# A graph layer on one core: four instead of eight units of a round take one tile's source columns by small copies

### What is the reference?

```python
h_nodes = _mlp2(x, node_W1, node_b1, node_W2, node_b2)
h_edges = _mlp2(edge_attr, edge_W1, edge_b1, edge_W2, edge_b2)
msg_in = jnp.concatenate([h_nodes[dst], h_nodes[src], h_edges], axis=-1)
msgs = _mlp2(msg_in, msg_W1, msg_b1, msg_W2, msg_b2)          # silu(h @ W1 + b1) @ W2 + b2
agg_sum = jax.ops.segment_sum(msgs, dst, num_segments=num_nodes)
counts = jax.ops.segment_sum(jnp.ones(...), dst, num_segments=num_nodes)
agg = agg_sum / jnp.maximum(counts, 1.0)[:, None]
upd = _mlp2(jnp.concatenate([x, agg], axis=-1), upd_W1, upd_b1, upd_W2, upd_b2)
out = x + upd                                                  # then a layer norm
...
x = _layernorm(x + out, axis=-1)
```

### What does the change do?

Four of the eight special units of a round become ordinary ones: GpSimd gathers all five of their tiles, 121 tiles of a round instead of 117, and the copies of a unit go from 18 or 19 to 9 or 10 on VectorE and from 22 or 23 to 11 or 12 on ScalarE. `LOAD`, the length of a unit's list of addresses, follows.

```diff
-SPECIAL = [1, 4, 7, 10, 13, 16, 19, 22]
+SPECIAL = [4, 10, 16, 22]
 COLS = dict(vector=58, scalar=70)
 COLBUF = 4
 LEADIN = 4
 HALF_AT = 13
 LIST_AT = (21, 8)
-LOAD = dict(vector=20, scalar=24)
+LOAD = dict(vector=12, scalar=12)
```

### What did one profiled run look like?

The page is one execution under the profiler, slowest core; times in us unless marked ns, Lnnn a source line. Parts: engine busy times, 40 slices in busy tenths (PEclk is TensorE's granted clock), DMA queues, the critical chain, the costliest instruction groups (busy, mean ns, idle before and its releaser), DMA issues.

```text
span 4604.6 us, 77916 instructions
## 1 busy us (share of the span) xinstructions
PE 3147.8 (68%) x16024; PEld 2453.6 (53%) x16024; DVE 2405.8 (52%) x15010; ACT 2377.8 (52%) x16028; POOL 2812.1 (61%) x2948
## 2 busy tenths in 40 slices
PE   3676676776667776767667666776666766676765
PEld 2555555555555555555555555555555555555554
DVE  3445455455455455554554554554554545545556
ACT  2555555555555555555555555555555555555554
POOL 5566666666666666666666666666666666666662
PEclk6666667667666666666676676666766666666676
DMA  6233333333333333333333333333333333333332
GB/s 180 58 78 75 75 68 79 71 80 73 78 78 66 79 72 75 80 76 75 69 82 71 78 72 78 80 70 68 75 75 80 75 75 72 70 77 80 73 78 45
DMA packets 260407, 352.16 MB, mean 76 GB/s; under 512 B 107803, under 2 KB 194696, under 8 KB 250063
## 3 DMA queue, kind: packets, MB, share of 16 engines
q1 hardware_dynamic: 163340, 245.78, 24.7%
q0 software_dynamic: 94624, 99.25, 11.2%
q10 hardware_dynamic: 1954, 2.07, 0.2%
HBM read 333.90 MB, written 12.93 MB: 75 GB/s over the span
## 4 chain that ended last, share of the span: by engine, by line
issue 25%; DVE 24%; another core or an unknown queue 15%; PE 15%; ACT 14%; DVEq 4%; ACTq 2%; DMA 1%; SPq 0%
DVE colbuf L632 10%; ACT colbuf L632 10%; PE p_pre L686 6%; DVE comb L902 5%; DVEq L617 4%; ACT comb L717 3%; PE p_sum L706 3%; PE p_hid L815 3%; ACTq L617 2%; PE p_pre L692 1%; DVE p_last L985 1%; ACT msg L711 1%; DVE agg L912 1%; DVE stats L995 1%
## 5 line engine op out<-in xcount | busy, mean ns | idle before, releaser
L800 POOL DMA_INDIRECT b_ring<-b_table,src x2925 | 2789.6, 954 | 1694.3 <-issue 739.1
L632 ACT COPY colbuf<-shared 64x4 uint8 x14089 | 1496.2, 190 | 370.4 <-issue 356.4
L706 PE MATMUL p_sum<-hot_ring,msg 128*65 128x64 f32 x6250 | 713.2, 286 | 1264.5 <-ACT msg L711 637.5
L706 PEld LDWEIGHTS p_sum<-hot_ring,msg 128*65 128x65 f32 x6250 | 639.0, 197 | 1581.1 <-DVE agg L912 931.5
L717 ACT ACTIVATE comb<-p_hid,b_e 64x320 f32<-64x320 f32 x1250 | 654.2, 523 | 1599.2 <-remote 712.0
L632 DVE COPY colbuf<-shared 64x4 uint8 x11674 | 1032.8, 187 | 698.2 <-issue 646.2
L686 PE MATMUL p_pre<-wa_ring,comb 128*128 128x64 f32 x6250 | 1194.8, 359 | 51.5 <-issue 51.1
L902 DVE SCALAR_TENSOR_TENSOR comb<-shared,p_const 64x640 f32<-64x640 int32 x625 | 554.2, 887 | 1243.8 <-remote 818.0
L686 PEld LDWEIGHTS p_pre<-wa_ring,comb 128*128 128x128 f32 x6250 | 1137.1, 274 | 49.9 <-issue 48.8
L815 PE MATMUL p_hid<-e_ring,w_e 128*128 128x320 f32 x1250 | 713.8, 665 | 72.9 <-ACT comb L717 33.1
L692 PE MATMUL p_pre<-b_ring,ident 128*128 128x320 f32 (+1 forms) x1250 | 624.1, 594 | 8.2 <-issue 8.1
(11 more groups left out here) (106 smaller groups left out, 590.6 us busy)
## 6 DMA issues: line engine op xcount, KB each, us to landing
e_ring<-in_edgeT SPq DMA_DIRECT2D x250, 320.0 KB
shared<-in_dst_row SPq DMA_DIRECT2D x125, 640.0 KB
b_ring<-b_table,src POOLq DMA_INDIRECT x2925
e_ring<-in_edgeT SPq DMA_DIRECT2D x50, 400.0 KB
shared<-in_dst_row SPq DMA_DIRECT2D x25, 800.0 KB
wa_ring<-a_table SPq DMA_DIRECT2D x625, 16.0 KB
work<-in_xT SPq DMA_DIRECT2D x25, 250.0 KB
work<-in_x SPq DMA_DIRECT2D x25, 250.0 KB
```

Of the source, the lines that this page charges most:

```text
L632: end = copy(colbuf[:, special % COLBUF, at:at + 1].bitcast(U8), of[j])
L706: last = eng.matmul(sums_of(i), msg[:, i % 2, k, :], hot_ring[:, i % HOTS, k, :], start=k == 0, stop=k == TILES - 1)
L800: eng.indirect_dma_start(b_ring[:, b_slot(i), k, :], None, b_table, bass.IndirectOffsetOnAxis(ap=src[:, u * TILES + k:u * TILES + k + 1], ...
```

### What were the times without the change?

| | before |
|---|---|
| time, median of 3 | 4615.08 us |
| time of the profiled execution | 4606.42 us |
| its span | 4604.6 us |
| mean granted TensorE clock | 0.665 |
| TensorE matmul busy | 3147.8 us (68%) |
| VectorE busy | 2405.8 us (52%) |
| ScalarE busy | 2377.8 us (52%) |
| GpSimd busy | 2812.1 us (61%), 2,925 gathers |
| chain that ended last | issue 25%, DVE 24%, unknown queue 15%, PE 15%, ACT 14% |
| copies of columns within it | DVE 10%, ACT 10% |

### Faster or slower?

Change in run time: +0.33%.

The changed kernel takes 4631.51 us (median of 10 runs, 4625.3 to 4632.99) against 4615.16 us for the kernel before, run beside it (10 runs, 4605.34 to 4619.63): a ratio of 1.0033, with a 95% interval of 1.0024 to 1.0043. It is slower by a third of a per cent, some 16 us, where a gain of over 500 us had been forecast. The span of the profiled execution is 4633.0 us, against 4604.6.

What follows compares the result with a forecast made beforehand. VectorE's and ScalarE's stalls were taken to set the pace, with GpSimd's floor close by after the change: 625 units at 6.25 us are 3,906 us, plus 127 start, 34 last update and a little pipeline fill, about 4,090 us (3,960 to 4,350).

Steps and rivals of the forecast that it cites:

- Four gathers more a round go into GpSimd's slack: GpSimd: four more gathers, 5 us a round or 126 us in all, fit its slack, 682.7 us of presumed slot waits.
- GpSimd's floor with 121 gathers is 152.5 us a round, 6.1 us a unit: GpSimd's gathers: 121 times 1.26 us, the least time a round can take after the change.
- 3,950 us: Whole kernel: the time that GpSimd alone would allow after the change.
- The 175 us that the prediction gives a round of before: Round before the change: about 175 us, against 147 us of gathers, so the gathers do not set the time.
- The pace is set by VectorE's and ScalarE's stalls, which shrink with the copies: VectorE and ScalarE copies: halving them halves 7 us of loss per four-unit chunk, 7.1 to about 6.1 us a unit.
- The stalls come while the next chunk streams in: VectorE and ScalarE: during the next chunk's transfer, single copies come only every 0.7 us, mostly from their own late instructions.
- The rival: GpSimd already sets the pace, and 100 gathers add 126 us: GpSimd's unnamed waits are its own fetch or queue, not slots: 4,741 us; chance of slower 0.09.

### Why was the prediction wrong?

The main cause of the measured outcome: GpSimd's gathers set the time, before and after. 100 more of them cost 122 us when they were added to the kernel before and 133 us on top of half the copies, 1.22 and 1.33 us each. A run of gathers holds up the other engines and TensorE's signals, and GpSimd has to fall idle to learn of free slots. With half the copies and the old 117 gathers a round the kernel took 4498.59 us, 118 us less than before; with the 100 gathers it takes 4631.51 us. The change trades a gain of 118 us for a loss of 133.

- *Four gathers more a round go into GpSimd's slack.* This step failed, and with it the forecast. TensorE was hardly idle ahead of the matmuls that read gathered rows (8.2 us in all), and GpSimd had 682.7 us of unnamed waits, which were read as waits for a free slot and so as slack. They were waits for slots, but the slots were already free: in 81% of the long idle stretches before the change, and in 97% after it, the matmul that frees the slot had ended before GpSimd's previous gather did, and the next gather started 4.1 and 6.6 us (median) behind that matmul. With only two gathers issued for a unit it is 0.27 us. Such idle time can't be filled with gathers, since it is what lets the signals through. When GpSimd was freed of the wait for slots altogether, the kernel took 6424.94 us, and TensorE ran 0.36 matmul passes a microsecond while gathers were issued, against 5.9 in the stretch behind, when nearly all had been issued.
- *GpSimd's floor with 121 gathers is 152.5 us a round, 6.1 us a unit.* Mis-sized. It was worked out from gathers and the 0.30 us between them alone, as if no wait had to come with them. In the trace after, 2,969 gathers took 4,421 us from first to last, 1.49 us each with the long stretches, so 180 us a round. The kernel without any copies in its rounds, at 117 gathers, took 4497.86 us: that, and not 3,950 us, is what GpSimd leaves, before the 100 gathers are added. (The 175 us that the prediction gives a round of before are 177.5 by its own 7.1 us a unit; nothing hangs on it.)
- *The pace is set by VectorE's and ScalarE's stalls, which shrink with the copies.* Wrong in size and in cause. The copies were what these engines happened to be at when they were held up. After the change the idle time ahead of the copies was 964 us less on both engines together (370.4 + 698.2 to 70.3 + 34.5), and idle time turned up elsewhere. TensorE had 755.7 us ahead of the second layer instead of 51.5 and 546.0 ahead of the window sums instead of 1264.5, in all as much as before, and VectorE and ScalarE had 2076.0 and 1888.5 us of unnamed waits for TensorE instead of 818.0 and 712.0. Forecast for the copies were some 600 us (7.1 to 6.1 us a unit), measured were 118, and taking the other half away gave nothing more. With half the copies and the old gathers GpSimd had 340 long idle stretches of 803 us instead of 492 of 929, as two units now mostly went by for one stretch; beyond the 0.30 us that any gap has, that is some 80 us less. Why fewer copies let two units go by, and why half the copies do it as well as none, was not found.
- *The stalls come while the next chunk streams in.* Not so: in the trace before, copies still come one by one, 0.7 us apart, from 2310 to 2313.5 us, when the DMA engines are 9% busy, and after the change TensorE starts one matmul or weight load in 0.7 us or more in stretches where the DMA engines are 11 to 26% busy. Nor is it the fetching of the copies' instructions: in the trace before, a packet of an instruction queue was under way in 53 of the 1,007 us of idle time ahead of copies in gaps over 0.15 us, 5%, against 7% of the whole span. The Trainium skill, "Runtime: NRT & Kernel Launch", section "Instruction fetch mechanics", says that the cost of going on to the next 16 KiB block of instructions is mostly hidden; these 5% agree with it.
- *The rival: GpSimd already sets the pace, and 100 gathers add 126 us.* It had the price (122 us alone, 133 on top of half the copies) and the engine right, and lacked the 118 us that half the copies bring. Its reason, that the unnamed waits are GpSimd's own and not for slots, was not right: 97% of the long stretches before end 0.2 to 0.35 us behind a slot signal. It was given 9 in 100. What spoke for it: the wait had no name in the rows, and in the trace before 371 of the 492 long stretches come behind a run of 4 or 5 gathers, once for a unit.

The sum of the two parts, measured one by one (-118 us for half the copies, +122 for 100 gathers), is +5 us, and the whole measured +16; the rest is not explained. Where two gathers a unit were issued, 2586.28 us, TensorE was the limit (85% busy), so all other work fits in 2.6 ms and everything above it is the gathers' doing.

### What carries over to other kernels?

Before idle time is taken for slack, ask what ends it and when that was due: here a wait ended 0.26 us behind a signal that was itself 5 us late, and giving the engine more work cost the full price of the work. When an engine's waits have no name and those that it waits for run late too, take that engine's work away in one run; the 2,586 us with two gathers a unit say more than all shares of busy time. And a stall that only turns up elsewhere when the work behind it is halved (here ahead of TensorE's second layer and in the waits for TensorE, instead of ahead of the copies) did not belong to that work.

### What did the runs show of the hardware?

- Indirect DMAs issued back to back by GpSimd (128 rows of 256 bytes, 0.30 us from the end of one to the next) slow down TensorE, VectorE and ScalarE. In the kernel before, single copies of VectorE and ScalarE, which take 0.16 to 0.23 us, came 0.7 us apart in the second half of such a run and some 2 us beyond it. In the kernel whose gathers wait for no slot, no matmul reads what they move. A gather took 1.08 us there instead of 0.95, and TensorE started one instruction for each, every 1.4 us, half of them (53%) within 0.05 us of the end of a gather; its granted clock was 0.50 (1.2 GHz) in the 3,400 us. From 4,000 us on, with the last gathers issued at 4,290, it was 0.89. The Trainium skill, "SBUF — State Buffer", section "Who interferes with whom", says that a DMA never contends with a compute engine and that only the port pair shared by VectorE and GpSimd causes contention. TensorE has no part in that pair, and is held up here; the measurement decides. Whether it is the core's memory that they contend for, or something else between the engines, is not shown.
- The hold-up builds up and drains: in the kernel after, TensorE's signals in the first 3.1 us of a run of gathers come on time (that of the second layer at 2311.19 and the slot signal at 2313.83 us, in the run that begins at 2310.74). Later ones of that run do not: a source matmul ends at 2319.5 us, the run at 2323.03, and the slot signal comes at 2325.27, within 0.3 us of four other signals. The idle stretch behind a run of 5 gathers is 1.68 us (median, kernel before), behind one of 10 it is 2.54 us (kernel after). What they queue behind was not found. The Trainium skill, "DMA: Bandwidth & Descriptors", section "SWDGE vs HWDGE vs iDMA", says that GpSimd's cores write the descriptors of its DMAs into rings in SBUF; that would be one candidate, and no run here shows it.
- A memset of 128 x 64 on GpSimd between two gathers is nearly free: 0.17 us in a gap of 0.30, and the gathers start 1.28 us apart instead of 1.26.
